# Unread dense matmuls on TensorE in the gate chain and the first eleven turns of the mLSTM stage of a two-layer decoder

**Profiler page.** The page is one execution under the profiler, slowest core; times in us unless marked ns, Lnnn a source line. Parts: engine busy times, 40 slices in busy tenths (PEclk is TensorE's granted clock), DMA queues, the critical chain, the costliest instruction groups (busy, mean ns, idle before and its releaser), DMA issues. The chain is left out here.

```text
span 2103.5 us, 62415 instructions
## 1 busy us (share of the span) xinstructions
PE 1865.1 (89%) x23360; PEld 1476.1 (70%) x23422; DVE 1459.6 (69%) x3889; ACT 1447.1 (69%) x4195; POOL 1118.4 (53%) x1445
## 2 busy tenths in 40 slices
PE   5799788399999999699859999867999999999898
PEld 3566556277777777466648888745888888888787
DVE  7699748466666665477746676667777777777567
ACT  5588657388888888488848888746666666666542
POOL 5567437388888889455423333228444444545520
PEclk9999969699999999799989999998999999999999
DMA  3100000432222222000011111120000000000101
GB/s 87 36 25 25 12 8 3 97 91 71 73 72 73 70 73 76 12 2 2 2 42 32 32 32 32 27 69 4 5 15 17 3 18 5 15 15 3 55 8 38
DMA packets 60908, 72.51 MB, mean 34 GB/s; under 512 B 10553, under 2 KB 38985, under 8 KB 60353
## 3 DMA queue, kind: packets, MB, share of 16 engines
q1 hardware_dynamic: 51392, 64.32, 10.4%
q10 hardware_dynamic: 9216, 4.20, 0.7%
HBM read 51.46 MB, written 4.44 MB: 27 GB/s over the span
## 5 line engine op out<-in xcount | busy, mean ns | idle before, releaser
L1037 POOL TENSOR_TENSOR ff_hl<-ff_hid,ff_hh 128x512 fp32r<-128x512 f32 x272 | 351.3, 1307 | 89.4 <-ACT ff_hh L1280 81.8
L1897 POOL TENSOR_TENSOR sm_zsum<-sm_zsum,sm_logits 128x512 f32<-128x512 f32 x120 | 154.6, 1288 | 273.2 <-ACT sm_logits L1923 271.5
L1201 DVE TENSOR_TENSOR ff_hid<-ff_p_b,ff_gates 128x512 f32<-128x512 f32 x240 | 164.8, 687 | 151.9 <-ACT ff_p_b L1269 151.2
L1940 ACT ACTIVATE sm_sT<-sm_p_s 128x512 f32<-128x512 f32 x128 | 69.5, 595 | 219.3 <-PE sm_p_s L1733 219.3
L594 ACT ACTIVATE at_pr<-at_p_s,at_small 128x64 f32<-128x64 f32 x512 | 154.9, 329 | 60.4 <-DVE at_small L480 60.4
L1280 ACT ACTIVATE ff_hh<-ff_hid 128x512 fp32r<-128x512 f32 x272 | 169.9, 625 | 35.5 <-DVE ff_hid L1201 35.5
L1269 ACT ACTIVATE ff_p_b<-ff_p_h,ff_b 128x512 f32<-128x512 f32 x240 | 157.1, 655 | 20.7 <-PE ff_p_h L1100 19.6
L1909 POOL TENSOR_TENSOR sm_logits<-sm_logits,sm_peak 128x512 f32<-128x512 f32 x128 | 163.0, 1295 | 12.5 <-ACT sm_comb L1958 11.9
L1747 PE MATMUL sm_p_l<-g_phi,g_xnT 128*128 128x256 f32 x512 | 142.3, 404 | 26.5 <-ACT sm_logits L1968 25.4
L561 POOL TENSOR_TENSOR at_kblk<-at_kT,at_heads 128x512 f32<-128x512 f32 x128 | 131.7, 1049 | 37.8 <-PE at_p_s L459 26.4
L1098 PE MATMUL ff_p_h<-ff_xh,ff_w1h 128*128 128x512 f32 x272 | 113.8, 418 | 25.2 <-ACT ff_hid L1269 11.5
(11 more groups left out here) (297 smaller groups left out, 5603.2 us busy)
## 6 DMA issues: line engine op xcount, KB each, us to landing
ff_gates<-kept_gates SPq DMA_DIRECT2D x120, 256.0 KB, 3.1
xa_kturn<-xa_ksin SPq DMA_DIRECT2D x128, 64.0 KB, 2.0
at_turned<-at_terms SPq DMA_DIRECT2D x64, 64.0 KB, 1.9
sm_w<-in_w_soft SPq DMA_DIRECT2D x8, 512.0 KB, 3.4
ff_whole<-in_L_ffn_rW SPq DMA_DIRECT2D x30, 128.0 KB, 3.6
early_xs<-in_x ACTq DMA_DIRECT2D x32, 64.0 KB, 1.9
ld_ctx<-in_ctx ACTq DMA_DIRECT2D x32, 64.0 KB, 2.1
x_kept<-early_xs SPq DMA_DIRECT2D x1, 2048.0 KB, 7.4
```

Of the source, the lines that this page charges most:

```text
L1037: eng.tensor_tensor(hl[:, q, :], hid[:, q, :], hh[:, q, :].bitcast(F32), ALU.subtract).then_inc(h_split, 1)
L1201: dve.tensor_tensor(h, p_b[c % 2][:, :], gates[:, n % GR, :], ALU.mult).then_inc(scaled, 1)
L1897: pool.tensor_tensor(z, z, logits[:, j % RING_L, :, :], ALU.add).then_inc(summed, 1)
```

**Old kernel.**

- median of 3 runs: 2109.78 us (2108.49 to 2114.78)
- the profiled execution, its own time: 2105.3 us
- its span in the profile: 2103.5 us
- mean granted TensorE clock: 0.966 of full speed
- TensorE busy: 1865.1 us, 89%
- VectorE, ScalarE, GpSimd busy: 1459.6, 1447.1, 1118.4 us
- the mLSTM stage, gates to the last tile: about 263 to 390 us of the span

**Computes.**

```python
log_fg = jax.nn.log_sigmoid(fg)
cs = jnp.cumsum(log_fg, axis=2)
ltr = jnp.tril(jnp.ones((qh.shape[2], qh.shape[2]), dtype=bool))
log_fg_mat = jnp.where(ltr, cs - jnp.swapaxes(cs, 2, 3), -jnp.inf)
log_D = log_fg_mat + jnp.swapaxes(ig, 2, 3)
max_log_D = jnp.max(log_D, axis=-1, keepdims=True)
D = jnp.exp(log_D - max_log_D)
qk = jnp.einsum('bhsd,bhtd->bhst', qh, kh) / jnp.sqrt(jnp.float32(DH))
C = qk * D
normalizer = jnp.maximum(jnp.abs(jnp.sum(C, axis=-1, keepdims=True)), jnp.exp(-max_log_D))
h = jnp.einsum('bhst,bhtd->bhsd', C / (normalizer + EPS), vh)
# then: layer norm per head, scale, added to x; the next block starts with a layer norm
```

**Change tried.** A helper in TensorE's program issues n bf16 products of 128x128 by 128x256, of two constant tiles that are already on the chip, into a PSUM bank that nobody reads at that time. It is called with 16, 4 and 3 ahead of three waits in the chain of the gates. In the turns, 8 are issued ahead of the wait for the value copy in turns 1 and 2, and 4 behind that wait in turns 1 to 11. Nothing else changes.

```diff
             pe.wait_ge(consts_in, 16 * len(loads))
+
+            def keep_busy(n, bank=p_n):
+
+                for _ in range(n):
+                    pe.matmul(bank[:, 0:W], identb[:, :], mask[:, :], start=True, stop=True)
+
+            keep_busy(16)
             pe.wait_ge(gate_step, 4)
             pe.matmul(p_h[0][:, 0:P], tri[:, :], logf[:, :, :].rearrange("p t h -> p (t h)"), start=True, stop=True).then_inc(cs_done, 1)
+            keep_busy(4)
             pe.wait_ge(u_made, 3)
             pe.transpose(p_h[1][:, 0:P], nu[:, :, :].rearrange("p t h -> p (t h)"), g["ident"][:, :]).then_inc(u_turned, 1)
+            keep_busy(3)
             pe.wait_ge(max_made, 1)
             pe.transpose(p_h[2][:, 0:P], negM[:, :], g["ident"][:, :]).then_inc(max_turned, 1)
             pe.wait_ge(sel_made, 1)
...
                 k = t
                 if has(k):
 
+                    if 0 < k < 3:
+                        keep_busy(8, p_h[1])
                     if has(k - 1):
                         pe.wait_ge(v_copied, k)
+                    if 0 < k < 12:
+                        keep_busy(4)
                     if has(k - 7):
                         pe.wait_ge(norm.copied, k - 6)
```

**Estimate beforehand.** The prediction took the granted clock, at half from soon after 275 to near 303 us, to bind the first turns. Gains of 6.3 + 1 less charges of 1.7 and 1.3 gave 4.3 us off 2109.8: 2105.5 us, 8 in 10 between 2100 and 2110.5.

**Outcome.** About level: a run takes 0.38% less time than it did.

The changed kernel takes 2103.86 us (median of 19 runs), the kernel before 2111.03 us in as many. The medians lie 7.2 us apart. The ratio is 0.9962, with a 95% interval of 0.9952 to 0.9972: 8 us less, 5.9 to 10.1 by the interval. One of its runs took 2220.45 us with a clock of 0.833 over the whole kernel; it is left out of the ratio.

What follows compares the result with a forecast made beforehand.

Steps and rivals of the forecast that it cites:

- The clock stays full into the turns: From gates into first turns: the likeliest case, the sixteen products fill a 3.29 us wait and the clock then stays full.
- VectorE and GpSimd set the pace at full clock: In the turns at full clock: a turn takes 2.86 us, of which TensorE idles 0.44 us.
- Six turns shrink by 1.05 us each, 6.3 us: In the first turns: about six go from 3.91 to 2.86 us at full clock, a gain of 6.3 us.
- the charges: In the turns: costs set against the gains, 1.7 us for four products a turn and 1.3 us for sixteen further ones.
- The first decay products come 1 us earlier: Ahead of the turns: the first decay products end about 1 us earlier, bringing the exponentials forward.
- A charge of 1.7 us for four products a turn in eleven turns: Turns 1 to 11: products ahead of the value product delay VectorE by 0.1 to 0.2 us a turn, 1.7 us.
- A charge of 1.3 us for the sixteen further products: Turns 1 and 2: the sixteen further products cost about 1.3 us.
- One product costs half to three quarters of 0.20 us: On TensorE: an added product costs at most 0.20 us, estimated at half to three quarters of that back to back.
- The sum: Whole kernel: 6.3 + 1 - 1.7 - 1.3 = 4.3 us off 2109.8 us.
- within 0.3%: Whole kernel: time within 0.3% (6.3 us) of before, chance 0.64; faster by more 0.28, slower 0.08.
- The slower side: Clock falls near 276 us, no early return; 60 products cost up to 0.35 us each: 2125 us, slower chance 0.08.

**Why the prediction was right in its mechanism and too low in its gain.**

**The main cause.** The kernel gained 8 us (ratio 0.9962, 0.9952 to 0.9972) because the first six or seven turns of the mLSTM stage run at 2.4 GHz instead of 1.2 GHz. In the profile before, the granted clock was 0.50 from 276 to 303 us and a turn took 3.91 us; in the profile after it is 1.00 there. In the paired profiles the stage gains 6.8 us up to the 13th decayed product: 1.3 us up to the first, 5.5 us from it to the 13th. Of the 1.3 us, 0.26 us came ahead of any added product and is not the change's. That it is the dense work and not merely more work on TensorE was shown by products of the same number and the same 256 columns of data, but with 32 rows by 32 columns of weights instead of 128 by 128: the clock stayed at half until 347 us, and the kernel took 0.77% more than before.

**The clock stays full into the turns: right in the profiles of the change, not sure in general.** The prediction called this the likeliest case. It was so in both profiled executions of the change, and with the products in the turns alone the clock fell at 275 us, though it had come up as early. In three variants with the same 23 products in the gates the clock fell near 276 to 277 us all the same. Those products alone gained 0.16% (0.01 to 0.32%); the products of the turns alone, with a clock that fell near 275 us and came back near 285 us, gained 0.38% (0.25 to 0.51%), as much as all together. The gain is carried by the turns' products; what those of the gates add is inside the intervals.

**VectorE and GpSimd set the pace at full clock: right, but not from the rows given.** Those rows show TensorE waiting for VectorE only. The trace has the rest: once a turn VectorE waits 0.24 us for GpSimd's reciprocal roots and GpSimd 0.41 us for VectorE. TensorE was also not busy all the while at half clock, but only from 280 us on; from 275 to 280 us it was busy for 3.83 of 5 us.

**Six turns shrink by 1.05 us each, 6.3 us: about right, before the charges.** From the first to the 13th decayed product six intervals shrank by 0.5 to 1.4 us, together 5.5 us. This contains what the added products cost.

**The first decay products come 1 us earlier: right.** Counted from the last transposes of the gates, the first decayed product on VectorE starts 10.83 us later before and 9.80 us after: 1.03 us.

**A charge of 1.7 us for four products a turn in eleven turns: wrong, and this is the step that failed.** The prediction saw that four products about fill the 0.44 us in which TensorE idles each turn. It charged 0.1 to 0.2 us a turn all the same, because they stand ahead of the value product, whose copy leads over the squares to VectorE. That delay did not reach VectorE. Its turns are 2.85 us apart with the four products (298.43 to 301.29 us) and 2.85 us without them (312.69 to 315.54 us). Its last wait for the squares ends at 285.41 us and its last for an exponential at 286.84 us; from then until 360 us it waits for GpSimd, once a turn. TensorE's turn with the four is 2.69 us, below that pace, so they only fill its wait for VectorE (0.43 us a turn without them). In turns 1 to 3, where VectorE still waited for exponentials, the four may have cost something; no run separates that. With the four left out of all eleven turns the kernel gained 0.51% (0.33 to 0.70%), and the change measured beside it 0.54% (0.33 to 0.76%): no cost is seen in the total.

**A charge of 1.3 us for the sixteen further products: too high, by an estimate.** The eight of turn 1 stand in a wait: behind them TensorE still waited 0.16 us for the copied values. The eight of turn 2 do delay: between the third and the fourth decayed product 3.41 us pass, and 2.54 us to the next, a difference of 0.87 us. How much of this reaches the later turns, which go at VectorE's and GpSimd's pace, was not measured; more than the 0.87 us it can hardly be. Removing the sixteen gave 0.9950 (0.9933 to 0.9967), not distinguishable from the change.

**One product costs half to three quarters of 0.20 us: right.** Sixteen take 1.91 us in a row; with 0.27 us for one alone this is (1.91 - 0.27) / 15 = 0.109 us each at 2.4 GHz. At 1.2 GHz eight take 1.89 us, and one alone 0.42 us: (1.89 - 0.42) / 7 = 0.21 us each. The Trainium skill, page "TensorE: Matmul & The Clock Gate", section "Wait — 56ns, not 53.3ns?", states the columns divided by the clock and about 2.5 ns on top back to back at full clock, which is 0.109 us for 256 columns; the trace agrees.

**The sum.** Without the charges of 3.0 us it reads 6.3 + 1 = 7.3 us, against 6.8 us in the stage, 7.2 us between the medians and 8 us by the ratio. With them it was 4.3 us. If the two gains are taken as forecast, the added products cost the stage some 0.5 to 0.8 us in all, an estimate from 7.3 us less the 6.8 us, or less 6.5 us without the 0.26 us that are not the change's. The predicted 2105.5 us and its range held the measured 2103.86 us, but "within 0.3%" was put as likeliest, and the kernel came out 0.38% faster (0.28 to 0.48%, so the line is just inside the interval). The charges alone moved the forecast across that line.

**The slower side.** The prediction's strongest way to a slower kernel, 2125 us, was a clock that falls and does not return while the added products cost double. That is what the thin products did (2130.06 us against 2113.11 us for the kernel before, a turn 4.87 instead of 3.91 us). Its price of 0.35 us for each full product at half clock was too high: they take 0.21 us each in a row, and four lengthened a turn at half clock by 0.68 us, 0.17 us each. With the products in the turns alone the clock did fall, and came back within 4 us of the start of the first twelve, so that side did not come about.

**What stays open.** Why the clock holds through the gates in one execution and not in another. Also, three variants gained more in their medians than in the stage of their profile: without the eight products of turns 1 and 2 the stage gained 1.7 us and the kernel 0.50%, without the four a turn 2.1 us and 0.51%, with the products in the turns alone 3.4 us and 0.38% (1% is 21 us). The profiled execution was the slowest of seven in the first (2109.59 us, the fastest 2095.15 us), the third slowest of ten in the second (2107.47 us, the fastest 2095.02 us) and the slowest of five in the third (2109.39 us, the fastest 2104.62 us). In the first two the clock may have held in other runs; that is not shown, and in the third, which adds nothing in the gates, a clock that held would need another cause.

**What to carry to other kernels.**

A TensorE that counts as busy can still sit at half clock: read the granted clock of a stage's windows beside its busy time, and take the pace of the same loop at either level from the trace. Where real products are small, a few unread full-array products at the head of the loop can bring the clock up, after which the same loop may hold it; try them in the first turns. Here the four a turn and the eight in turns 1 and 2 could each be left out without a loss that the runs show, while products in the waits ahead of the loop gained only 0.16% by themselves. Price them against the wait that TensorE has in a turn at full clock: here its turn with four of them, 2.69 us, stayed below the 2.85 us of VectorE, and they cost nothing in those turns although they stood ahead of a product that others wait for. Make the filler use the whole array: filler of 32 rows by 32 columns of weights kept the clock down and took its full price. Sizes between were not tried.

**What the runs showed of the hardware that was not expected.**

The same turns ran on at either clock. At 0.50 the turns of 3.91 us left the clock at half from 279 us until the first transpose of a normed tile at 301.49 us. With the clock brought up by eight products in each of turns 1 and 2, the same turns without any filler took 2.19 us and kept it at 1.00 from 290 us to the first such transpose at 298.20 us, and behind it. This is one profile.

The Trainium skill, page "TensorE: Matmul & The Clock Gate", section "What's actually happening", says that the gate follows "how busy the PE has been recently". Here TensorE was busy for all of 285 to 300 us at 0.50, and with thin products still at 340 us; by these rows its busy time alone does not tell the clock.

The clock came back the earlier, the more full-array products the first turns held: near 303 and 304 us with none, 294 us with four a turn, 290 us with eight in turns 1 and 2, 285 us with both. With thin filler it was near 347 us. Each is one profile. The whole array is not needed in every case: near 269 us in the kernel before, the clock came up while TensorE ran the gates' own f32 products, of 128 rows by 32 columns of weights over 512 columns of data, busy all the while from 265 us on.
